# The node numbers of the relational comparisons held in PSUM instead of SBUF, in a two-layer graph network

## The edit

A VectorE copy puts the 16 node numbers (int16 in SBUF) as f32 into PSUM bank 7, and the comparison reads them there, in all turns but the last. The transposes of h2 went by five through four banks (4 to 7); they now go by four through banks 4 and 5, seven groups instead of five, the last of one tile.

```diff
+IOTA_BANK = 7
...
+            step(dve.tensor_copy(ps[:, IOTA_BANK, 0:WIN], iota16[:, 0:WIN]))
             dve.wait_ge(ld_coef, 16)
             pairs = Turn(dve, "pair", NT)
-            iota_w = iota16[:, 0:WIN].unsqueeze(1).broadcast_to([P, BASES, WIN])
-
-            def operands(c, first=False):
+
+            def operands(c, first=False, nodes=ps[:, IOTA_BANK, 0:WIN]):
...
-                    dve.scalar_tensor_tensor(kpair[:, u, :, :], iota_w, dl,
+                    dve.scalar_tensor_tensor(kpair[:, u, :, :], nodes.unsqueeze(1).broadcast_to([P, BASES, WIN]), dl,
                                              coef_flat[:, ds(tiles * -BASES + NT * BASES, BASES)].unsqueeze(2)
                                              .broadcast_to([P, BASES, WIN]),
                                              ALU.is_equal, ALU.mult).then_inc(pair_in, 1)
...
-            operands(TURNS - 1)
+            operands(TURNS - 1, nodes=iota16[:, 0:WIN])
...
-            for b in range(NG // BATCH):
+            for b in range(H_TURNS):
                 if b >= 2:
                     pe.wait_ge(h2_copied, b - 1)
-                for i in range(BATCH):
-                    at = 2048 + (b % 2) * 1024 + i * P
-                    last = pe.transpose(psf[:, at:at + P], h2[:, b * BATCH + i, :], ident[:])
+                for i in range(min(4, NG - 4 * b)):
+                    last = pe.transpose(ps[:, RING + b % 2, i * P:(i + 1) * P], h2[:, 4 * b + i, :], ident[:])
                 last.then_inc(h2_turned, 1)
-            pe.wait_ge(h2_copied, NG // BATCH)
+            pe.wait_ge(h2_copied, H_TURNS)
...
-            for b in range(NG // BATCH):
+            for b in range(H_TURNS):
                 act.wait_ge(h2_turned, b + 1)
-                at = 2048 + (b % 2) * 1024
-                act.copy(h2T[:, b * BATCH * P:(b + 1) * BATCH * P], psf[:, at:at + BATCH * P]).then_inc(h2_copied, 1)
+                n = min(4, NG - 4 * b) * P
+                act.copy(h2T[:, b * 4 * P:b * 4 * P + n], ps[:, RING + b % 2, 0:n]).then_inc(h2_copied, 1)
```

## The computation

```python
W_rel = jnp.einsum('rb,bio->rio', w_comp, weight)      # 64 types out of 16 bases
h_all = jnp.einsum('ni,rio->nro', h, W_rel)
msg = h_all[src, etypes] * norm                        # 50000 edges
agg = jax.ops.segment_sum(msg, dst, num_segments=3125) # dst is sorted
x = x + relu(agg + h_bias + h @ loop_weight)
```

## Where the time went without the edit

| what | value |
|---|---|
| time, median of 3 runs | 1097.66 us |
| span of the profiled execution | 1095.7 us |
| GpSimd: gathers, line 574 | x391, first starts at 568.2 us, last at 1080.1 us |
| TensorE: pair products, line 1138 | x1180 instructions (two a pair), 315.9 us busy |
| TensorE: products with the bases, line 1118 | x800, 95.8 us busy |
| VectorE: comparison, line 879 | x590, 486 ns each, 286.5 us busy |
| VectorE: copy from the ring, line 876 | x590, 233 ns each, 137.6 us busy |
| ScalarE: copies of h2 transposed, line 1264 | five of 128x640, 0.69 us each, from 587.48 us |
| VectorE: first-layer sums, PSUM and SBUF input, 128x256 f32, line 841 | 424 ns each |
| VectorE: the same shape, both inputs in SBUF, line 846 | 425 ns each |

### Its profile

How to read it: one execution, slowest core, us unless ns; L and a number is a source line. 1 busy time by engine, 2 the same in 40 slices (tenths; PEclk the granted TensorE clock), 3 DMA queues, 4 the chain that set the end, 5 groups by cost and what they waited for, 6 DMA issues and landing times.

```text
span 1095.7 us, 27742 instructions
## 1 busy us (share of the span) xinstructions
PE 854.5 (78%) x5568; PEld 597.2 (55%) x5569; DVE 778.7 (71%) x2431; ACT 358.1 (33%) x706; POOL 466.4 (43%) x533
## 2 busy tenths in 40 slices
PE   4766776665667689999934988898888888888766
PEld 3622222222234479999923666666666666566445
DVE  6889999987766264454444777777777878888654
ACT  0413455565666500000223444444343332221100
POOL 2022222212100000001127777777777777777773
PEclk9688777665565589999966999999999999999868
DMA  3012333443433200001276111111111111112112
GB/s 110 1 45 79 91 100 103 111 112 102 111 83 79 77 1 2 1 2 31 83 232 182 48 50 48 49 49 50 50 49 50 51 50 50 50 51 53 50 51 86
DMA packets 64849, 73.25 MB, mean 67 GB/s; under 512 B 12804, under 2 KB 53179, under 8 KB 64667
## 3 DMA queue, kind: packets, MB, share of 16 engines
q1 hardware_dynamic: 48362, 37.30, 12.2%
q0 software_dynamic: 16432, 35.29, 11.9%
HBM read 43.85 MB, written 8.22 MB: 48 GB/s over the span
## 4 chain that ended last, share of the span: by engine, by line
PE 35%; DVE 18%; issue 15%; POOL 9%; DVEq 8%; DMA 7%; ACT 5%; POOLq 2%; SPq 1%; ACTq 0%
PE ps L1070 13%; PE ps L1138 10%; POOL CT L574 8%; PE ps L989 7%; DMA CT<-h_dram,src_col 5%; DVE CT L876 4%; DVE ohbuf L757 3%; PE ps L1118 2%; ACT stage L1218 2%; DVEq L879 2%; DVE CT L879 2%; ACT ps L1220 2%; DVEq L115 2%; DVE ohbuf L754 2%; POOLq L530 2%
## 5 line engine op out<-in xcount | busy, mean ns | idle before, releaser
L574 POOL DMA_INDIRECT CT<-h_dram,src_col x391 | 394.1, 1008 | 125.2 <-issue 96.3
L1138 PE MATMUL ps<-CT 128*128 128x256 f32 x1180 | 315.9, 418 | 72.0 <-DVE CT L879 44.1
L1138 PEld LDWEIGHTS ps<-CT 128*128 128x128 f32 x1180 | 211.2, 198 | 171.0 <-issue 151.3
L879 DVE SCALAR_TENSOR_TENSOR CT<-iota,dlP,CT 128x256 f32<-128x256 int16 x590 | 286.5, 486 | 5.6
L876 DVE COPY CT<-CT 128x128 f32 x590 | 137.6, 233 | 139.7 <-PE ps L1138 66.5
L989 PE MATMUL ps<-ohbuf 128*128 128x400 bf16 x395 | 143.7, 463 | 63.2 <-POOLq L533 36.8
L1277 ACT COPY CT<-ps 128x256 f32<-128x256 f32 x200 | 77.8, 389 | 328.0 <-PE ps L1138 324.1
L1218 ACT CAST stage<-ps 128x800 bf16<-128x800 f32 x100 | 82.5, 825 | 158.8 <-PE ps L989 157.6
L512 POOL DMA_DIRECT2D u<-types_dram x49 | 31.7, 651 | 230.5 <-ACT ps L1220 103.4
L989 PEld LDWEIGHTS ps<-ohbuf 128*128 128x128 bf16 x395 | 41.5, 105 | 149.6 <-issue 134.2
L1070 PE MATMUL ps<-u,CT 128*128 128x192 bf16 x1250 | 108.0, 249 | 6.3 <-DVEq L807 6.3
(11 more groups left out here) (170 smaller groups left out, 643.7 us busy)
## 6 DMA issues: line engine op xcount, KB each, us to landing
CT<-stage SPq DMA_DIRECT2D x200, 100.0 KB, 3.0
u<-types_dram POOLq DMA_DIRECT2D x49, 128.0 KB, 2.9
CT<-h_dram,src_col POOLq DMA_INDIRECT x391, 2.6
coef_dram<-coef_out POOLq DMA_DIRECT2D x49, 64.0 KB, 2.5
CT<-coef_dram SPq DMA_DIRECT2D x1, 3048.0 KB, 13.3
out<-CT SPq DMA_DIRECT2D x4, 256.0 KB
ohbuf<-x SPq DMA_DIRECT2D x3, 320.0 KB, 3.8
x_dram<-ohbuf SPq DMA_DIRECT2D x3, 320.0 KB, 3.0
```

The costliest lines, as they stand in the source:

```text
L574: pool.indirect_dma_start(out=gring[:, (j + 1) % GRING, :], out_offset=None, in_=h2_dram, in_offset=bass.IndirectOffsetOnAxis(ap=src_col[: ...
L879: dve.scalar_tensor_tensor(kpair[:, u, :, :], iota_w, dl, coef_flat[:, ds(tiles * -BASES + NT * BASES, BASES)].unsqueeze(2) .broadcast_to( ...
L1138: pe.matmul(ps[:, ds(summed.place(counts[u][0], RING), 1), 0:WIN * BASES], gpair[:, u, :], kpair[:, u, :, :].rearrange("p b d -> p (b d)") ...
```

## Forecast, written ahead of the run

The prediction took GpSimd's 391 back-to-back gathers to bound the kernel from 568.2 us on. Gathers and sums both allowed 20 to 24 us; it took 20 from about 1098 us, with small costs, for 1078 us, range 1071 to 1093.

## On the chip

Change in run time: -1.7%.

The kernel after takes 1079.08 us (median of 4 runs, 1076.36 to 1080.71), the kernel before beside it 1097.79 us. The ratio is 0.9826, with a 95% interval of 0.9807 to 0.9845: faster by 18.7 us. The profiled execution has a span of 1076.2 us, against 1095.7 us before. Three of the lines named before have moved down by one: the gathers are line 575, VectorE's copies line 877, the comparison line 880. The products keep theirs (1138 and 1118).

The account below looks back on a forecast made before the run.

Parts of the forecast that it names:

- The main cause: GpSimd gathers wait on VectorE's second SBUF input; without that, 0.94 us each, 394 to 368 us, last issued 20-25 us earlier.
- The rival that the coefficients, which still come from SBUF, keep the gathers waiting: Gathers on GpSimd still wait and the time stays at 1098 us; called lesser, within 0.2% given 0.08.
- That the comparison keeps its time: VectorE's comparison, reading node numbers from PSUM, should keep its 0.49 us.
- The way to the slow side: VectorE's comparison some 0.05 us longer from PSUM, pairs at 0.82 us, sums set the end, about 1105 us; slower given 0.05.
- That the sums could follow only in part: VectorE and TensorE set the pace to about 1010 us, then gathers; gathers and sums allow 20 to 24 us, 20 taken.
- the last comparison end near 1062 us: On VectorE, the last 80 pairs at 0.77 us need 62 us, ending near 1062 instead of 1085 us.
- a loss where the two chains meet: Where gathers and sums meet, some of the allowed 20 to 24 us is lost; 20 is taken.
- The small terms: Regrouped transposes cost under 1 us (two more ScalarE copies); the copy into PSUM about 0.2 us.

## Afterwards

### Why the prediction was right

The forecast was 1078 us, from 1071 to 1093; it came to 1079.08 us.

**The main cause.** The forecast said that a gather on GpSimd stands still while a comparison on VectorE reads a second tensor from SBUF, and that this wait goes when the node numbers lie in PSUM. It does: a gather that started between 0.10 and 0.33 us into a comparison (176 of 391) was held up until the comparison was about 0.36 us old, and the gathers, one behind the other, set the end of the kernel. With the node numbers in PSUM a gather takes 946 ns in the mean instead of 1008, 24 us less over 391 of them, and the kernel 1079.08 us instead of 1097.79. With the same numbers, in the same type as after the change, in an SBUF tile instead, gathers took 1005 ns and the kernel 1098.41 us; the memory alone makes the difference. The rival that the coefficients, which still come from SBUF, keep the gathers waiting did not come about. The Trainium skill (SBUF — State Buffer, "Who interferes with whom") says that a VectorE instruction with two SBUF inputs contends with a GpSimd instruction that reads SBUF, because its second input comes through a read interface that both share. The traces agree, in the form of 1.13 us for a gather started 0.17 us into such a comparison and 0.94 us for one started 0.18 us into a comparison without the second SBUF tensor. Which of GpSimd's own reads waits there no trace shows.

**That the comparison keeps its time** was right: 486 ns before, 482 after. The way to the slow side, a comparison slower out of PSUM, did not come about.

**That the sums could follow only in part** was the step that needed most care, and it held. The sums go by pairs, 590 in all: for each, VectorE copies the gathered rows and makes a comparison, and TensorE multiplies the two. Up to 1000 us both kernels stand at the same pair. Of the rest, from 1010 us on, VectorE waited 16.8 us for gathered rows before the change and 2.1 us after it. The gathers' last start moved 22.7 us forward, the span only 19.5 us. Leaving out a fourth of the gathers, which ends them near 1015 us, gave 1079.93 us with the node numbers in SBUF and 1079.52 us with them in PSUM. So the sums bound the kernel at about 1079.5 us, and what the change gives stops there: the rest of the 24 us is slack. The waiting also went with a lower TensorE clock: from 1020 to 1060 us, where VectorE made 36 pairs before the change and 45 after, the granted clock was 0.83 and then 0.74 of the full 2.4 GHz before, and 1.00 and then 0.91 after. How much of the 18.7 us came by that way stays open.

**Where a size was off.** The forecast let the last comparison end near 1062 us, by 0.77 us for each of the last 80 pairs. It ended at 1065.9 us (1085.2 before). In the kernel after, VectorE adds the transposed results to the rows of x between 1055.2 and 1059.2 us, ahead of its last ten pairs; the count by pairs had no room for that. With a fourth of the gathers left out the sums ended only 18.3 us earlier than before (1079.93 against 1098.24 us), not the 23 us that an end at 1062 instead of 1085 us would give. The forecast took 20 of its 20 to 24 us, for a loss where the two chains meet that it did not work out; that this covered the adds, and came within 1.3 us of the measured 18.7, is in part luck.

**The small terms.** Regrouping the transposes from five groups to seven, with the small copy into PSUM, was priced at some 1 us. With those two alone the kernel took 1098.05 us, a ratio of 1.0002 (0.9989 to 1.0015): nothing that can be measured. The page after shows two more ScalarE copies of h2, but shorter ones, and the first pair product starts at 593.35 us instead of 593.86.

### What to carry to other kernels

Where GpSimd's gathers set the pace, look at how long each one takes against what VectorE was doing when it started: durations of 0.94, 1.03 and 1.13 us of one and the same instruction are waits that no idle column shows. A small constant operand that VectorE reads again and again can move to PSUM without making that instruction longer (486 ns before, 482 after), if one bank is free; here the banks of a transpose had to be regrouped for it, and other VectorE copies became longer, as told below. And before counting such a gain, ask how far behind the next chain is: a copy of the kernel that leaves out every fourth gather measured that bound here directly, 1079.93 us, within 1 us of what the change reached.

### What was not expected of the hardware

VectorE's copies of the gathered rows out of the ring buffer (SBUF to SBUF, f32, 128x128) are in turn held up by gathers, and the change brought more of it. In the kernel after, a copy that starts 0.13 us into a gather takes its usual 0.22 us. The one that starts 0.64 us into the gather of 799.75 us takes 0.36 and ends at 800.75, just after the gather's end at 800.69. In both kernels a copy that starts 0.23 to 0.38 us ahead of a gather's end lasts until 0.04 to 0.06 us behind that end, and one that starts 0.44 us or more ahead of it takes 0.21 to 0.26 us. Of the 590 copies about 45 took 0.28 us or more before, and about 100 after. A likely reason, which no run tests alone, is that the held-up starts had kept the gathers in step with the comparisons. Before, the gathers that start inside a comparison crowd at some places (63 between 0.25 and 0.30 us into it, 2 between 0.30 and 0.35); after, they spread (19 and 22), and so meet the copies more evenly. It costs VectorE 10.4 us of busy time (137.6 to 148.0), but not the pace of the sums, which stand at the same pair at 1000 us in both kernels. The same section of the Trainium skill says of a VectorE instruction in a two-port mode and a GpSimd instruction that whichever is issued first holds the shared pair of ports for its whole instruction; the copies that pass through the first half of a gather unhindered do not bear that out for a gather as the trace records it.
